# Selective-scan blocks rebuilt: state rows by (n, batch), C as TensorE weights, decays turned by transposes, dt·x by a broadcast DMA, 40-step blocks

## The chip, the cores and the metric

One NeuronCore of a Trainium2 chip (trn2) runs the whole program. The metric is device time in microseconds (us), the lower the better. TensorE is called PE, VectorE DVE, ScalarE ACT, GpSimd POOL; SP issues the DMAs.

## The reference

Four layers follow each other, each as `x = x + layernorm(layer(layernorm(x)))`, on x of 8 sequences × 1024 steps × 128: a Mamba-2 layer, a two-deep local attention layer, a selective-scan layer, and a mixture of experts. The change touches only the third. Cut to what matters (B = 8, L = 1024, 256 channels d, 16 states n):

```python
xc = silu(causal_conv4(x_branch) + conv_b)          # [B, L, 256]
dt = soft_clamp(softplus(xc @ W_dt.T + b_dt), ...)  # [B, L, 256]
Bp, Cp = xc @ W_B.T, xc @ W_C.T                     # [B, L, 16]
dA = exp(soft_clamp(dt[..., None] * A, -8, 8, 0.5)) # [B, L, 256, 16]
dB = dt[..., None] * Bp[:, :, None, :]
def step(h, inp):                                   # h: [B, 256, 16]
    h = h * dA_t + dB_t * x_t[:, :, None]
    nrm = sqrt(sum(h * h, axis=(1, 2)))
    h = where(t % 10 == 0, h * minimum(20 / (nrm + 1e-8), 1), h)
    y = einsum('bdn,bn->bd', h, C_t) + D_param * x_t
```

Every tenth step the whole state of a sequence is rescaled by its norm, so the scan is 104 segments of 10 steps (the first one padded by 9), each needing the norm at the end of the one before. Then `y * silu(gate)` goes through `W_out`.

## The kernel before

`scan_layer` runs three parts one after the other. `scan_layer_rows` normalises x and leaves it transposed in `xnT`. `scan_layer_blocks` is the scan. `scan_layer_end` adds and normalises. Each engine has its own hand-written instruction list inside a block; they meet only at semaphores (class `Steps`: `mark` counts, `need` waits), so an engine stands still at each wait and everything behind it in its list stands too.

`scan_layer_blocks` works on 52 blocks of 20 steps, that is two segments each. Channels lie on the partitions (256 = K × 128, K = 2). The state of a segment is `state[:, k, seg]`: per partition 256 rows (q, batch, n) of 1 + 10 steps, steps innermost. For one segment:

- ACT makes `decay`: 32 Tanh a block, one for each (q, n), 160 elements each (L1707), then two Exp of 2560 (L1713). The same list holds the softplus, the clamp, and the Silu of the convolution and the gate, in `gates`, `decays`, `softplus`, `out`.
- B and C go to DRAM and come back broadcast to all partitions with one DMA a block (`rep`, L1619).
- DVE writes the scan's input (`inputs`, L1916, two of 1280), runs the scan over 2816 elements (`segment`, L1928), squares and sums the last step (L1931, L1932), and, with the norm from PE (L1795) and POOL (L1655), makes the factor and the next segment's start (`carry`, L1937 to L1942).
- POOL multiplies the state by C (L1659, two of 1280).
- PE adds the 16 states up by 32 products with the identity (`outputs`, L1808), and multiplies by the weights (L1766, L1769, L1783, L1787, L1833).

Of the kernel before, what the change touches and what calls it, by code (L numbers as in the profile page):

```python
# [1479 lines left out]
def scan_layer_blocks(nc, xnT, spread, out_rows, w, const):  # L1480

    NS, K = 16, 2
    ROWS = K * B * NS
# [2 lines left out]
    DT_MID, DT_RAD = (0.1 + 0.001) / 2.0, (0.1 - 0.001) / 2.0  # L1490
# [1048 lines left out]
```

How the kernel before makes its waits and increments, by code:

```python
    def need(self, eng, turn, n):  # L37
        eng.wait_ge(self.sem, turn * self.per + (1 + n))
# [1 line left out]
    def before(self, eng, turn, back, n):  # L40
        eng.wait_ge(self.sem, turn * self.per + (1 + n - back * self.per))
# [158 lines left out]
        @block.sync  # L201
        def _(sp):
            for to, of in loads:
                sp.dma_start(to[:], of).then_inc(loaded_w, 16)
            sp.sem_inc(stored, 1)
            sp.dma_start(xt[:, 0], x_rows[0]).then_inc(loaded, 16)
            xn_ready.need(sp, 0, 1)
            sp.dma_start(xt[:, 1], x_rows[1]).then_inc(loaded, 16)
            def store(seq):
                out_ready.need(sp, seq, C)
                sp.dma_start(o_rows[bass.ds(seq, 1)].squeeze(0), yo[:]).then_inc(stored, 16)
            with sp.Fori(0, B - 2) as seq:
                store(seq)
                sp.dma_start(xt[:, bass.ds(seq % 2, 1)].squeeze(1), x_rows[bass.ds(seq + 2, 1)].squeeze(0)).then_inc(loaded, 16)
            store(B - 2)
            store(B - 1)
            sp.wait_ge(stored, 16 * B + 1)
# [1 line left out]
        @block.gpsimd  # L224
        def _(pool):
            marks = (in_rstd, y_rstd, out_rstd, xdt_ready, xdec_ready, xskip_ready, y3_ready, yg_ready)
            for s in marks:
                pool.sem_inc(s.sem, 1)
            pool.memset(minus_half[:], -0.5).then_inc(pool_own, 1)
            pool.wait_ge(pool_own, 1)
            def inverse_root(var_ready, turn, n, rstd_ready, to, of):
                var_ready.need(pool, turn, n)
```

## Time and profile before

| | us |
|---|---|
| median of 3 runs (5749.13 to 5767.27) | 5749.88 |
| profiled execution: its span, first to last instruction | 5737.1 |
| scan rows, set-up excluded (3237.0 to 3347.3) | 110.3 |
| scan blocks, start to the first scan (3347.3 to 3394.3) | 47.0 |
| scan blocks, first scan to last scan (3394.3 to 5222.1) | 1827.8 |
| scan blocks, after the last scan starts (5222.1 to 5252.1) | 30.0 |

The profiled execution has its span and no time of its own beside it. The median is 12.8 us above that span. Start times in the rows are microseconds from the span's start. A row with "xN" in a timeline is N instructions in a run, from the first one's start to the last one's end. One float32 product is two MATMUL instructions in the trace; a transpose is one. L numbers are lines of the kernel before.

### The profile page before, as it was taken

What the parts mean: (1) busy time and instruction counts of PE and PEld (TensorE: products, weight loads), DVE (VectorE), ACT (ScalarE), POOL (GpSimd) and SP (SyncE); (2) the same over time, 40 slices, a digit from 0 to 9 for tenths busy, and PEclk for the clock granted to TensorE, in tenths of its full rate; (3) what the DMA queues carried; (4) which work ended last, traced back from release to release, by engine and by line L of the source; (5) the groups of instructions that cost most, each with busy time, mean ns of one, the idle gap of its engine ahead of it and who ended that gap; (6) DMA issues with size and microseconds to landing.
All of it is one profiled execution on the core that took longest, in us unless ns stands there. A gap on an engine that the chain in (4) does not pass through costs nothing. (4 is left out here: it accounts for less than half of the span.)

```text
span 5737.1 us, 83736 instructions
## 1 busy us (share of the span) xinstructions
PE 4240.0 (74%) x27706; PEld 3360.8 (59%) x27706; DVE 4150.7 (72%) x7570; ACT 2807.1 (49%) x5996; POOL 2173.8 (38%) x1370
## 2 busy tenths in 40 slices
PE   7888847777777777787777437777777777774587
PEld 4554535555555665565555337776777777774355
DVE  4555466666565666667666559999999999995688
ACT  4444434444444444454444255666666666660122
POOL 2433443333333333333333124444444444442233
PEclk9898878899899998899988767788888787885788
DMA  0000010000000000000000122222222222222200
GB/s 21 7 15 15 4 47 3 10 3 11 3 11 3 4 9 3 10 3 10 3 6 3 39 90 77 76 76 76 76 76 76 76 78 75 76 95 73 69 22 22
DMA packets 170114, 207.98 MB, mean 36 GB/s; under 512 B 50783, under 2 KB 161738, under 8 KB 163083
## 3 DMA queue, kind: packets, MB, share of 16 engines
q1 hardware_dynamic: 169867, 204.61, 10.9%
q8 instruction: 164, 2.69, 0.2%
q14 instruction: 83, 0.68, 0.0%
HBM read 174.10 MB, written 26.30 MB: 35 GB/s over the span
## 5 line engine op out<-in xcount | busy, mean ns | idle before, releaser
L1808 PE MATMUL c_bank<-c_state,c_ident 128*128 128x80 f32 x6528 | 834.3, 290 | 0.0
L1808 PEld LDWEIGHTS c_bank<-c_state,c_ident 128*128 128x128 f32 x6528 | 817.1, 207 | 18.6 <-issue 18.6
L1928 DVE TENSOR_TENSOR_SCAN c_state<-c_decay,c_state 128x2816 f32<-128x2816 f32 x104 | 626.6, 6025 | 21.6 <-ACT c_decay L1713 5.9
L1659 POOL TENSOR_TENSOR c_state<-c_state,c_rep 128x1280 f32<-128x1280 f32 x208 | 625.1, 3025 | 6.8 <-DVE c_state L1928 6.8
L1655 POOL TENSOR_TENSOR c_norm<-c_ssum,c_half_pow 128x8 f32<-128x8 f32 x103 | 238.7, 2317 | 1018.5 <-DVE c_ssum L1922 1018.5
L1707 ACT ACTIVATE c_decay<-c_dt,c_a_scale 128x160 f32<-128x160 f32 x1664 | 538.2, 421 | 5.2
L976 PE MATMUL b_bank<-b_w_qkv,b_hT 128*128 x768 | 438.6, 721 | 38.4 <-issue 24.6
L837 POOL TENSOR_TENSOR b_rstd<-b_var,b_minus_half 128x4 f32<-128x4 f32 x32 | 32.2, 1006 | 1070.1 <-DVE b_var L1136 1070.1
L911 ACT ACTIVATE b_probs<-b_shifted_s 128x512 f32<-128x512 f32 x256 | 161.3, 630 | 548.4 <-DVE b_shifted_s L1226 548.4
L1916 DVE TENSOR_TENSOR c_state<-c_rep,c_dtx 128x1280 f32<-128x1280 f32 x208 | 410.6, 2016 | 10.4 <-DVE c_dtx L1902 7.9
L966 PE MATMUL b_bank<-b_ident,b_rot 128*128 128x128 f32 x1024 | 167.0, 316 | 285.5 <-DVE b_rot L1200 285.5
L832 POOL TENSOR_TENSOR b_inv<-b_ss,b_minus_half 128x16 f32<-128x16 f32 x128 | 371.0, 2898 | 0.0
L1225 DVE TENSOR_REDUCE b_row_max<-b_bank 128x4 f32<-128x512 f32 x256 | 177.1, 692 | 251.5 <-PE b_bank L1000 179.9
L966 PEld LDWEIGHTS b_bank<-b_ident,b_rot 128*128 128x128 f32 x1024 | 133.7, 162 | 370.6 <-issue 352.5
L1795 PE MATMUL c_bank<-c_ssq,c_ones 128*128 128x8 f32 x206 | 52.4, 327 | 370.5 <-DVE c_ssq L1932 370.3
L976 PEld LDWEIGHTS b_bank<-b_w_qkv,b_hT 128*128 128x128 f32 x768 | 171.6, 237 | 239.3 <-issue 239.3
L825 POOL TENSOR_TENSOR b_rot_cos<-b_shifted_s,b_tab_now 128x512 f32<-128x512 f32 x128 | 178.3, 1393 | 342.6 <-ACT b_shifted_s L884 342.6
L1200 DVE TENSOR_TENSOR b_rot<-b_rot_sin,b_inv 128x1024 f32<-128x1024 f32 x128 | 267.6, 2090 | 50.0 <-issue 24.7
L1795 PEld LDWEIGHTS c_bank<-c_ssq,c_ones 128*128 128x128 f32 x206 | 43.7, 264 | 385.1 <-DVE c_ssq L1932 385.1
L1207 DVE TENSOR_REDUCE b_ss<-b_square 128x16 f32<-128x1024 f32 x128 | 156.2, 1220 | 133.0 <-ACT b_square L883 124.5
L1937 DVE TENSOR_SCALAR c_fac<-c_norm 128x8 f32<-128x8 f32 x103 | 239.0, 2321 | 10.0 <-POOL c_norm L1655 10.0
L1766 PE MATMUL c_bank<-c_xnT,c_w_conv 128*128 (+1 forms) x832 | 235.3, 471 | 14.4 <-DVE c_state L1882 14.4
(336 smaller groups left out, 10983.2 us busy)
## 6 DMA issues: line engine op xcount, KB each, us to landing
c_rep<-scan_spread SPq DMA_DIRECT2D x52, 2560.0 KB, 8.8
c_xt<-after_attention SPq DMA_DIRECT2D x16, 512.0 KB, 4.1
scan_out<-c_rows SPq DMA_DIRECT2D x104, 40.0 KB
a_xt<-in_x SPq DMA_DIRECT2D x8, 512.0 KB, 4.8
after_mamba<-a_yo SPq DMA_DIRECT2D x8, 512.0 KB, 3.5
b_xt<-after_mamba SPq DMA_DIRECT2D x8, 512.0 KB, 5.4
after_attention<-b_last_rows SPq DMA_DIRECT2D x8, 512.0 KB, 3.5
scan_rows<-c_xn SPq DMA_DIRECT2D x8, 512.0 KB, 3.9
```

Of the source, the lines that this page charges most:

```text
L832: inv_ready.mark(pool.tensor_tensor(inv[:, c % 2].rearrange("p a h -> p (a h)"), ss[:, c % 2].rearrange("p a h -> p (a h)"), minus_half[:] ...
L966: ins = pe.transpose(bank[6 + a][:, j * P:(j + 1) * P], rot[:, c % 2, a, 2 * j:2 * j + 2].rearrange("p h e -> p (h e)"), ident[:])
L976: ins = pe.matmul(bank[3 * (c % 2) + j][:], hT[:, c * P:(c + 1) * P], w_qkv[:, bass.ds(depth, 1), j].squeeze(1), start=True, stop=True)
L1200: rot_ready.mark(dve.tensor_tensor(rot[:, c % 2].rearrange("p a h e -> p (a h) e"), rot_sin[:, c % 2].rearrange("p a h e -> p (a h) e"), w ...
L1655: norm_ready.mark(pool.tensor_tensor(norm[:], ssum[:], half_pow[:], ALU.pow))
L1659: ins = pool.tensor_tensor(h, h, rep[:, k, 1, :, seg], ALU.mult)
L1707: ins = act.activation(d6[:, :, q, :, n, 1:1 + SEG], dt[:, q].rearrange("p b (s t) -> p s b t", s=2), ACT.Tanh, scale=a_scale[:, q, n:n + 1])
L1766: pe.matmul(bank[0][:, q * B * (1 + BLK):(q + 1) * B * (1 + BLK)], w_conv[:, j, q], xnT[:, :, bass.ds(blk * BLK + j, 1 + BLK)], start=(j = ...
L1808: pe.matmul(to, ident[:], s6[:, q, n, :, 0:SEG], start=(n == 0), stop=False)
L1916: ins = dve.tensor_tensor(to, rep[:, k, 0, :, seg], wide(dtx[:, k, q, :, seg * SEG:(seg + 1) * SEG], 2, [P, B, NS, SEG]), ALU.mult)
L1928: scan_ready.mark(dve.tensor_tensor_scan(h, decay[:, k, seg].rearrange("p r t -> p (r t)"), h, 0.0, ALU.mult, ALU.add))
L1937: own(dve.tensor_scalar(fac[:], norm[:], 1e-8, None, ALU.add))
```

## The change

The scan blocks are rewritten; the other layers are as they were.

- Blocks are 40 steps, 26 of them, four segments each; still 104 segments of 10.
- The state's partitions are (n, batch) = 16 × 8, its 256 rows are the channels d. `state` and `decay` stay [128, 256, 1 + 10], steps innermost, so two neighbours in d are 11 floats (44 bytes) apart.
- Tanh still has channels on partitions: 8 a segment, 320 elements each (`tanhs`), into `th` [.., n, b, 40 steps]. PE turns each step by transposes (`decays_in`, 20 a segment) whose weights read `th` with 160 bytes between neighbours. ACT's Exp reads the turned values from PSUM, 2 steps at a time (512 elements), and writes `decay` with 44 bytes between neighbours (`exps`, 5 a segment).
- dt·x is made on POOL, turned on PE, copied by ACT, written to DRAM (80 KB) and read back broadcast to the 16 n (1280 KB a segment), three segments ahead. B is copied into PSUM.
- `inputs` is two products on DVE (1024 and 1536 elements), one operand in SBUF, one in PSUM, written with 44 bytes between neighbours.
- The norm: one Square on ACT with its sum, one product on PE, a maximum on DVE, one power and one product on POOL.
- C is placed by POOL into weights `cpad`, and `outputs` is 10 float32 products of 256 columns, in three groups of 32, 32 and 16 output rows; the product on POOL over the whole state and the 32 identity products are gone. y is then copied by DVE, turned back on PE with the D term (`turn_y`), gated and projected, 80 tokens at a time.
- `xnT` goes through DRAM; the 8352-element memset of it (L1440) goes, one store a sequence comes.

The diff, cut: what stands on PE, ACT, POOL and DVE for one segment s of block blk.

```diff
-BLK = 2 * SEG
+BLK = 4 * SEG
...
+            def factor(blk, s):
+
+                if not there(blk, s + 1):
+                    return
+                over_ready.wait(pool, blk, s + 1)
+                carried.wait(pool, blk, s)
+                fac_ready.mark(pool.tensor_tensor(fac[:], over[:], minus_half[:], ALU.pow))
+                fac_ready.wait(pool, blk, s + 1)
+                mm_y.wait(pool, blk, s)
+                carried.mark(pool.tensor_tensor(state[:, (s + 1) % 2, :, 0], state[:, s % 2, :, SEG],
+                                                fac[:, 0:1].to_broadcast([P, K * P]), ALU.mult))
...
+            def exps(blk, s):
+                if not there(blk, s):
+                    return
+                scanned.wait(act, blk, s - 1)
+                for p in range(NP):
+                    t_tanh.wait(act, blk, s * NP + p + 1)
+                    exp_read.mark(act.activation(decay[:, s % 2, :, 1 + PAIR * p:1 + PAIR * (p + 1)].rearrange("p d t -> p t d"),
+                                                 tan_bank[(s + p) % 2][:].rearrange("p (t d) -> p t d", t=PAIR), ACT.Exp, scale=16.0))
...
+            def square(blk, s):
+                if not there(blk, s + 1):
+                    return
+                scanned.wait(act, blk, s + 1)
+                sq_ready.mark(act.activation(squares[:], state[:, s % 2, :, SEG], ACT.Square, scale=1.0 / 20.0, accum_out=ssq[:, 0:1]))
...
+                for s in range(SEGS):
+                    nxt, at = (s + 1) // SEGS, 8 * ((s + 1) % SEGS)
+
+                    def some(lo, hi):
+                        tanhs(blk + 1 + nxt, (j + 1 + nxt) % 2, at + lo, at + hi)
+
+                    exps(blk + nxt, (s + 1) % SEGS)
+                    if s == 2:
+                        softplus(blk + 2)
+                        for q in range(K):
+                            x_in(blk + 3, (j + 3) % RING, q)
+                        gate_in(blk + 3, (j + 3) % RING, 0)
+                        clamp_tanh(blk + 2, j % 2)
+                    some(0, 3)
+                    if s == 0:
+                        bc_in(blk + 2)
+                    dtx_rows_in(blk, s + 3)
+                    out(blk, s - 3)
+                    if s == 2:
+                        gate_in(blk + 3, (j + 3) % RING, 1)
+                    some(3, 6)
+                    square(blk, s)
+                    some(6, 8)
...
+            def decays_in(blk, k, s):
...
+                for p in range(NP):
+                    exp_read.wait(pe, blk, s * NP + p - 1)
+                    to = tan_bank[(s + p) % 2][:].rearrange("p (t q d) -> p t q d", t=PAIR, q=K)
+                    for t in range(PAIR):
+                        for q in range(K):
+                            ins = pe.transpose(to[:, t, q], th[:, k, q, :, :, s * SEG + PAIR * p + t].rearrange("p n b -> p (n b)"), ident[:])
+                    t_tanh.mark(ins)
...
+            def outputs(blk, s):
...
+                scanned.wait(pe, blk, s + 1)
+                cpad_ready.wait(pe, blk, s + 1)
+                yrow_ready.wait(pe, blk, s)
+                for i in range(4):
+                    for g in range(3):
+                        t = 4 * g + i
+                        if t < SEG:
+                            m = 32 if g < 2 else 16
+                            ins = pe.matmul(y_dtx[32 * g:32 * g + m, 0:K * P], cpad[:, s % 2, t, 0:m], state[:, s % 2, :, t],
+                                            start=(i == 0), stop=(i == (3 if g < 2 else 1)))
+                mm_y.mark(ins)
...
+            def turn_y(blk, j, s):
...
+                    pe.matmul(yT_ps[:, q, 0:TOK], yrow[:, q * P:(q + 1) * P], ident[:, 0:TOK], start=True, stop=False)
+                    ins = pe.matmul(yT_ps[:, q, 0:TOK], d_diag[:, q], xc[:, j, q, :, s * SEG:(s + 1) * SEG].rearrange("p b t -> p t b"),
+                                    start=False, stop=True)
...
+                for s in range(SEGS):
+                    nxt, prev = (s + 1) // SEGS, -1 if s == 0 else 0
+                    decays_in(blk + nxt, (j + nxt) % 2, (s + 1) % SEGS)
+                    if s == 0:
+                        for m in range(K):
+                            project_dt(blk + 2, (j + 2) % RING, m)
+                    elif s == 2:
+                        project_gate(blk + 3, (j + 3) % 2, 0)
+                    outputs(blk, s - 1)
+                    if s == 0:
+                        project_bc(blk + 2, (j + 2) % RING)
+                    turn_dtx(blk, s + 3)
+                    late = -1 if s < 2 else 0
+                    turn_y(blk + late, (j + late) % RING, (s - 2) % SEGS)
+                    project_out(blk, s - 3)
+                    if s == 1:
+                        for q in range(K):
+                            project_x(blk + 3, (j + 3) % 2, q)
+                    elif s == 2:
+                        project_gate(blk + 3, (j + 3) % 2, 1)
+                    norms(blk, s)
...
+            def inputs(blk, j, s, part):
...
+                at = j * BLK + s * SEG
+                u_ready.mark(dve.tensor_tensor(state[:, s % 2, :, 1 + lo:1 + hi].rearrange("p d t -> p t d"), dtx_rep[:, s % 2, lo:hi],
+                                               wide(b_of[:, at + lo:at + hi], 2, [P, hi - lo, K * P]), ALU.mult))
...
+                for s in range(SEGS):
+                    nxt = (s + 1) // SEGS
+                    scan(blk, s)
+                    inputs(blk + nxt, (j + nxt) % RING, (s + 1) % SEGS, 0)
+                    excess(blk, s)
+                    inputs(blk + nxt, (j + nxt) % RING, (s + 1) % SEGS, 1)
+                    lagging(blk, j, s)
+                    if s == 0:
+                        argument(blk + 2)
```

ACT, one block of before: the list from the load ahead of the convolution's Silu. `c_soft` is the argument of softplus, `c_bank` PSUM.

```order
L1685 ACT_TABLE_LOAD
L1685 ACTIVATE c_xc<-c_bank,c_conv_b 128x168 x2
L1687 ACTIVATE c_sg<-c_bank 128x320
L1695 ACTIVATE c_soft<-c_soft,c_dt_shift 128x320
L1699 ACTIVATE c_dt<-c_soft,c_dt_mid 128x320
L1707 ACTIVATE c_decay<-c_dt,c_a_scale 128x2x8x10 x32
L1713 ACT_TABLE_LOAD
L1713 ACTIVATE c_decay<-c_decay 128x256x10 x2
L1721 ACTIVATE c_bc<-c_bank 16x160
L1722 ACTIVATE c_bc<-c_bank 16x160
L1725 ACTIVATE c_soft<-c_soft 128x320
L1726 ACT_TABLE_LOAD
```

ACT in the changed kernel, the segment s = 2 of a block, the only one with this extra work. `c_tan` holds the turned Tanh.

```order
L1861 ACTIVATE c_decay<-c_tan 128x2x256 x5
L1830 ACTIVATE c_soft<-c_soft 128x640
L1832 ACT_TABLE_LOAD
L1832 ACTIVATE c_soft<-c_soft 128x640
L1808 ACT_TABLE_LOAD
L1808 ACTIVATE c_xc<-c_in,c_conv_b 128x328 x2
L1816 ACTIVATE c_sg<-c_in 128x320
L1838 ACTIVATE c_soft<-c_soft,c_dt_shift 128x640
L1841 ACTIVATE c_dt<-c_soft,c_dt_mid 128x640
L1851 ACTIVATE c_th<-c_dt,c_a_scale 128x320 x3
L1870 ACTIVATE c_dtxT<-c_y_dtx 80x256
L1878 ACTIVATE c_rows<-c_mix 80x128
```

The three table loads a block stay three but a block is now four segments, not two. Ahead of the copy of `c_rows`, which waits for PE, stand five Exp, three Tanh and the copy of `c_dtxT`; behind it three Tanh and then the Square that the norm needs.

PE before, from the norm of a block's second segment to its next `outputs`.

```order
L1795 MATMUL c_bank<-c_ssq,c_ones 128x8
L1766 MATMUL c_bank<-c_xnT,c_w_conv 128x168 x8
L1769 MATMUL c_bank<-c_xnT,c_w_gate 128x160 x2
L1833 MATMUL c_bank<-c_w_out,c_yg 80x128 x4
L1808 MATMUL c_bank<-c_state,c_ident 128x80 x16
L1809 MATMUL c_bank<-c_xc,c_d_diag 128x80
L1808 MATMUL c_bank<-c_state,c_ident 128x80 x16
L1809 MATMUL c_bank<-c_xc,c_d_diag 128x80
```

PE in the changed kernel, a segment without projections (s = 3); the third to fifth rows of `outputs` are left out.

```order
L1994 MATMUL c_tan<-c_ident,c_th 128x128 x20
L2019 MATMUL c_y_dtx<-c_state,c_cpad 32x256 x2
L2019 MATMUL c_y_dtx<-c_state,c_cpad 16x256
...
L2019 MATMUL c_y_dtx<-c_state,c_cpad 32x256 x4
L2004 MATMUL c_y_dtx<-c_ident,c_dtx 80x128 x2
L2032 MATMUL c_mix<-c_ident,c_yrow 128x80
L2033 MATMUL c_mix<-c_xc,c_d_diag 128x80
L2032 MATMUL c_mix<-c_ident,c_yrow 128x80
L2033 MATMUL c_mix<-c_xc,c_d_diag 128x80
L2043 MATMUL c_mix<-c_w_out,c_yg 80x128 x2
L2052 MATMUL c_mix<-c_ssq,c_same_b 128x1
```

The norm's product (`c_ssq`) now stands last in each segment, behind the transposes, the output products, the turn of y and the projection; before it stood first.

## Rows read from the trace of the kernel before

**Rows 1.** The page, first row

```profile
span 5737.1 us, 83736 instructions
```

**Rows 2.** Windows: length, busy of each engine (xcount), granted clock, DMA share, GB/s

```profile
3347.30:3394.30 47.00, 19.61 (x92) 16.61 (x92) 8.19 (x24) 25.44 (x54) 0.10 (x1) 0.68 0.26 84
3394.30:5222.10 1827.80, 1383.64 (x9298) 1300.20 (x9298) 1692.42 (x1282) 1145.84 (x2393) 854.85 (x309) 0.81 0.21 76
5222.10:5252.10 30.00, 21.02 (x110) 19.95 (x109) 8.06 (x7) 0.76 (x2) 5.77 (x2) 0.67 0.02 5
```

**Rows 3.** Timeline of DVE, one block: start, us, line, shape, xcount

```profile
4203.12 6.02 DVE L1928 TENSOR_TENSOR_SCAN c_state<-c_decay,c_state 128x2816 f32<-128x2816 f32 x1
...
4210.81 2.89 DVE L1916 TENSOR_TENSOR c_state<-c_rep,c_dtx 128x1280 f32<-128x1280 f32 x2
...
4219.92 6.03 DVE L1928 TENSOR_TENSOR_SCAN c_state<-c_decay,c_state 128x2816 f32<-128x2816 f32 x1
...
4228.55 5.40 DVE L1916 TENSOR_TENSOR c_state<-c_rep,c_dtx 128x1280 f32<-128x1280 f32 x2 [0.25 <-DVE c_dtx L1902]
...
4237.75 6.02 DVE L1928 TENSOR_TENSOR_SCAN c_state<-c_decay,c_state 128x2816 f32<-128x2816 f32 x1
```

**Rows 4.** POOL groups: xcount | busy us, mean ns | idle before

```profile
L1659 POOL TENSOR_TENSOR c_state<-c_state,c_rep 128x1280 f32<-128x1280 f32 x208 | 625.1, 3025 | 6.8 <-DVE c_state L1928 6.8
...
L837 POOL TENSOR_TENSOR b_rstd<-b_var,b_minus_half 128x4 f32<-128x4 f32 x32 | 32.2, 1006 | 1070.1 <-DVE b_var L1136 1070.1
```

**Rows 5.** Timeline of PE in the scan blocks, at full clock

```profile
4204.85 3.73 PE L1808 MATMUL c_bank<-c_state,c_ident 128*128 128x80 f32 x32
...
4234.59 1.10 PE L1833 MATMUL c_bank<-c_w_out,c_yg 128*80 128x128 f32 x8 [1.64 <-DVE c_yg L1954]
```

**Rows 6.** Timeline of PE in attention: transposes, half-width products, the next row

```profile
2997.72 0.60 PE L1012 MATMUL b_bank<-b_ident,b_probs 128*128 128x128 f32 x4
2998.25 0.69 PE L1025 MATMUL b_bank<-b_v_own,b_probsT 128*64 128x65 f32 x16
2998.86 1.16 PE L1046 MATMUL b_bank<-b_w_o,b_rot 128*128 x8
```

**Rows 7.** Timeline of PE in the expert layer: 512 columns; the next start

```profile
5380.66 1.88 PE L2289 MATMUL d_bank<-d_xnT,d_w 128*128 128x512 f32 x4
5382.38 1.95 PE L2300 MATMUL d_bank<-d_w,d_hid 128*128 128x128 f32 x16
```

**Rows 8.** ACT groups: xcount | busy us, mean ns | idle before

```profile
L1707 ACT ACTIVATE c_decay<-c_dt,c_a_scale 128x160 f32<-128x160 f32 x1664 | 538.2, 421 | 5.2
L1713 ACT ACTIVATE c_decay<-c_decay 128x2560 f32<-128x2560 f32 x104 | 237.5, 2332 | 0.6
...
L895 ACT ACTIVATE b_probsT<-b_bank 128x512 f32<-128x512 f32 x256 | 148.5, 580 | 4.2 <-PE b_bank L1012 4.2
...
L1713 ACT ACT_TABLE_LOAD x51 | 65.4, 1283 | 0.9
...
L335 ACT ACTIVATE a_sq<-a_yg 128x256 f32<-128x256 f32 x64 | 26.8, 418 | 56.0 <-POOL a_yg L263 52.4
```

**Rows 9.** Timeline of PE late in the scan blocks, after a wait

```profile
5205.22 7.04 PE L1808 MATMUL c_bank<-c_state,c_ident 128*128 128x80 f32 x32
```

**Rows 10.** Windows: late L1808 work; PE behind a wait

```profile
5205.30:5212.20 6.90, 6.90 (x34) 6.90 (x34) 0.00 (x0) 0.00 (x0) 0.00 (x0) 0.50 0.00 0
...
4227.00:4233.00 6.00, 5.85 (x22) 5.60 (x22) 5.65 (x7) 2.22 (x3) 5.02 (x3) 0.56 0.00 0
```

**Rows 11.** Tile c_state and line L567: ns min/median/max, first and last start

```profile
L1931 DVE TENSOR_TENSOR c_sq<-c_state x104: 605/610/640, 3400.3 to 5228.1; 128x256 f32<-128x256 f32 x104
L1942 DVE TENSOR_TENSOR c_state<-c_state,c_fac x103: 606/617/634, 3410.5 to 5221.4; 128x256 f32<-128x256 f32 x103
...
L567 DVE TENSOR_TENSOR a_state<-a_state,a_e_tot x64: 416/417/418, 62.7 to 705.5; 64x256 f32<-64x256 f32 x64
```

**Rows 12.** The page, DMA issues: xcount, KB each, us to landing

```profile
c_rep<-scan_spread SPq DMA_DIRECT2D x52, 2560.0 KB, 8.8
```

More of the change, by code:

```diff
@@ L1591, in there, with turns, run, block_there @@
-        def there(blk):
+        def turns(step):
+            def run(eng):
+                for n in range(HEAD):
+                    step(n, n % RING)
+                with eng.Fori(0, (BLOCKS - HEAD - TAIL) // RING) as four:
+                    for j in range(RING):
+                        step(four * RING + (HEAD + j), (HEAD + j) % RING)
+                for n in range(BLOCKS - TAIL, BLOCKS):
+                    step(n, n % RING)
+            return run
+        def block_there(blk):
             return not isinstance(blk, int) or 0 <= blk < BLOCKS
-        def is_last(blk, back=0):
-            return isinstance(blk, int) and blk == BLOCKS - 1 - back
@@ new lines, in _ @@
+            for n in range(3):
+                for q in range(K):
+                    x_in(n, n, q)
+                for q in range(K):
+                    gate_in(n, n, q)
+            for n in range(2):
+                bc_in(n)
+                softplus(n)
+                clamp_tanh(n, n)
+            for s in range(3):
+                dtx_rows_in(0, s)
+            tanhs(0, 0, 0, K * NS)
+            tanhs(1, 1, 0, 8)
+            exps(0, 0)
+            turns(step)(act)
+            for s in range(3):
+                out(BLOCKS, s - 3)
@@ L1984, in first @@
-            def first(ins):
-                first_own.need(dve, 0, first_own.mark(ins))
-            argument(0)
-            argument(1)
-            times_x(0, 0)
-            first(dve.memset(dtx[:, 0, :, :, 0:PAD], 0.0))
-            inputs(0, 0, 0, first)
-            turns(dve, step)
-            gate(BLOCKS - 1, (BLOCKS - 1) % RING)
+                    mm_dt.wait(dve, blk, q + 1)
+                    soft_raw.mark(dve.tensor_scalar(soft[:, q], in_bank[q][:, 0:B * BLK].rearrange("p (b t) -> p b t", b=B),
+                                                    b_dt[:, q:q + 1], 80.0, ALU.add, ALU.min))
@@ L1997, in scan_layer_end @@
+            for n in range(2):
+                argument(n)
+            for part in range(NU):
+                inputs(0, 0, 0, part)
+            turns(step)(dve)
+            for s in range(2):
+                lagging(BLOCKS, BLOCKS % RING, s)
 def scan_layer_end(nc, x_in, rows_in, out_rows, x_out, w, const):
```

793 lines of the change are left out of this document (430 added, 363 removed).

## Prediction

> **What bounds the kernel now.** I read the page first for the span, 5737.1 us [rows 1]. The timed median, 5749.9, is 12.8 above it; the sum below is made on the span and carries the 12.8. The windows by stage come next: between the first and the last scan lie 1827.8 us, 103 steps from scan to scan, 17.75 each. In them DVE is busy 1692 us (93%), PE 1384, ACT 1146, POOL 855; the granted clock is 0.81 [rows 2]. The timeline of DVE shows what fills it: a block of two segments is 34.6 us from scan to scan; the scan takes 6.02, its input products 2.89 where DVE is alone and 5.40 where they meet POOL's [rows 3]. POOL needs 3.0 us for each of its products of 1280 [rows 4]. So a segment is DVE's list, stretched by POOL; PE and ACT have room.
>
> **The new lists.** DVE keeps the scan, 6.0. Its inputs have 2560 elements as before, one operand in PSUM, and POOL's long products are gone: 2.9 by the row without them. The norm's maximum, the copy and gate of y and the softplus argument are some 1.1. Sum 10.0 a segment, so DVE stops being the bound, and the question is PE and ACT.
>
> PE, at full clock. An instruction of 80 columns costs 3.73/32 = 0.117, one of 128 costs 1.10/8 = 0.137 [rows 5]. Four transposes take 0.53, from their start to the next row's; the 16 products behind them, alternately in the upper and lower half of the output rows, take 0.61 [rows 6]. 512 columns cost 1.72/4 = 0.43, so 256 cost 0.215 and 320 or 328 cost 0.27 [rows 7]. The 16 half-width ones of 65 columns would be 0.87 at that rate; 0.61 is 0.70 of it, so neighbours in other output rows overlap. For `outputs`, 20 instructions of 256 columns in three groups of rows: 4.3 one after another, 3.0 at that ratio. I take 3.0.
>
> ACT. An Exp of 512 from PSUM is 0.6 (the copy L895: 0.58). A Tanh of 160 occupies 538.2/1664 = 0.32, an element 237.5/104/2560 = 0.89 ns, so a Tanh of 320 is 0.47; a load is 1.28; Square of 256 is 0.42, I take 0.6 with its sum [rows 8].
>
> **The loop that sets the pace.** It is read from the two lists. In each segment ACT's copy of the rows waits for PE's `project_out` of the same segment; behind it stand three Tanh and the Square; PE's norm product, last in its segment, waits for that Square; and the next transposes stand behind the norm. So most of PE's list and half of ACT's are in series. A segment without extras (s = 3), in us from PE's first transpose:
>
> - Exp and transposes hand two PSUM banks to and fro: 0.6 + 0.1 + 0.53 + 0.1 for two Exp, 0.67 each (0.1 a handover, my estimate). The first starts at 0.6, the fifth ends at 3.9; PE is done at 3.3.
> - `outputs` to 6.3, two transposes of dt·x 6.6, turn of y (8 × 0.117) 7.5, projection (4 × 0.137) 8.1.
> - ACT: rows copied 8.5, three Tanh 9.9, Square 10.5; PE: norm 11.0.
>
> s = 0 adds 8 instructions of 320 and 4 of 328 columns ahead of the projection, 3.2: 14.2. s = 1 has 16 of 328 columns ahead of the norm, 4.4: PE reaches it at 12.5, ends at 12.9, so 2.5 of the 4.4 fill the wait. s = 2: ACT has, behind the Exps, four passes of 640 elements (3.1), two loads (2.6), three Silu (1.4) and own waits (0.2): 7.3, so 11.2; three Tanh, two copies, a little later the gate: 13.7; three Tanh 15.1, Square 15.7, norm 16.1. s = 3 then starts late by the last load (Exps at 15.7 + 0.9 + 1.3 = 17.9 instead of 16.7): 12.2. Four segments: 14.2 + 12.9 + 16.1 + 12.2 = 55.4, 13.85 each.
>
> **The clock.** In s = 2 PE waits 7 us. After a wait of 6 us the rows show a granted clock of 0.56 for the next 6; and 32 instructions that take 3.73 at full clock take 7.04 at 0.50, the lower level of 1.2 GHz [rows 9, 10]. So I charge 2.5 a block for transposes and outputs at half clock: 14.45 a segment.
>
> **What costs nothing.** The carry (maximum 0.2, power at most 1.0 by L837's four elements, product 0.6 at L1659's rate, handovers 0.3) and the scan, 8.1 in all, run from one norm to 1.8 before the next Square. POOL's small products may hold the scan up, as the 5.40 shows for the inputs, by 1.4 at most (480 elements); the 1.8 covers it, and without that cover the excess goes into each segment. DVE's list, 10.0, has 4 to spare.
>
> **Strides, the open price.** Neighbours in d now lie 44 bytes apart for Exp's writes, DVE's input writes, Square, the moving side of `outputs`, and 160 bytes for the transposes' weights. The trace has such access only on DVE: 256 elements, 44 bytes apart, take 0.61 (read) or 0.62 (read and written) against 0.42 side by side, 0.75 ns more an element [rows 11]. Lower bound for PE and ACT: nothing. Upper bound: 0.75 ns everywhere: Exp 0.98, four transposes 0.91, `outputs` +3.8, Square +0.2, DVE +1.9 (11.9, still hidden). Redone, the plain segment is: fifth Exp 6.2, transposes 5.2, outputs 12.0, projection 13.8, norm 16.8; the block 20.0 + 18.6 + 18.6 + 18.0 = 75.2, 18.8 a segment, 19.1 with the clock. For ACT I take the lower end, since its only long strided access is a write, and DVE's row with a strided write (0.617) costs no more than the one with two strided reads (0.610). For PE I take it too, less surely: its products of 80 columns in runs of 10 elements keep a pace of 0.117 [rows 5], but no row has a jump at every element. What I take may be wrong by the whole distance, and rivals 2 and 3 hold that.
>
> The Trainium skill, Advanced Engine Details and Errata, section Memory Cachelines, says that accesses which each go to another 16-byte line of SBUF pay a penalty. By that rule, trace agrees for DVE: 0.61 against 0.42; for PE and ACT no row here shows it. If it holds there at DVE's price the segment is the 19.1 above, against the 14.45 of my sum.
>
> **Data and ends.** The broadcast moves 1280 KB a segment; before it is 2560 KB for two and lands in 8.8 us [rows 12]. It is issued three segments ahead and its buffer comes free two ahead, over 20 us: hidden. The rows stage loses a memset and must let one more store land: −4. The start grows from 47.0 [rows 2]: 40 Tanh of 0.47 (18.6) in place of 32 of 0.32 (10.3), projections of three 40-step blocks, two softplus of double size: +30. The tail of 30.0 loses two rounds of 32 identity products at half clock: −13. Together +13, all three estimates.
>
> **Sum.** 103 × (14.45 − 17.75) = −340; −340 + 13 = −327 on the span: 5737 − 327 = 5410; +12.8: 5423. I say 5420.
>
> **Rivals.**
> 1. More overlap than 0.70 in `outputs`, and shorter queues. The three groups of rows at once would be 4.3/3 = 1.4, 1.6 less in the three segments where PE is in the loop: 1.2 a segment, 5300; with ACT's Tanh also hidden, down to 12.5 a segment, 5220. The floor is DVE's 10.0: 4965. For it: 0.61 for 16. Against: a product is two instructions in one group. In the Trainium skill, TensorE: Matmul & The Clock Gate, section on small matmuls, three tiles of 32 outputs are given as 2.38 times faster; 4.3/2.38 = 1.8 would give 5330. No row here has three groups. Chance 0.17.
> 2. The stride is paid in part (Exp's writes, or half of PE's reads): 15.3 to 17.2 a segment, 5510 to 5705. Chance 0.20.
> 3. Slower: PE's reads and ACT's writes pay 0.75 ns or more an element, in series as above. At 19.1 a segment: 5750 + 103 × 1.35 + 13 = 5900; with no overlap in `outputs` 6030. It decides once the loop grows by 3.2 over my 14.45, for example `outputs` at 6.2 instead of 3.0. For it: DVE's rows. Against: PE's pace is slower to begin with. Chance 0.18.
> 4. The segment gets shorter in work but the waits eat it, within 0.3% (17 us, about what a measurement can tell from no change): 0.04.
>
> **Numbers.** My forecast (loop at 13.8 to 15.2, 5360 to 5500) has 0.41; rivals 0.17, 0.20, 0.18, 0.04. Faster 0.78, same 0.04, slower 0.18. The likeliest gives the time, 5420. The range leaves out most of the slower case and the fastest tail: 5210 to 5790.
>
> **What the profile after will show.** Right: scan to scan 14 to 15 us on average, 11 to 12 in s = 3, 16 in s = 2; PE's norm product waiting for ACT's Square in three of four segments; DVE's longest idle ahead of the scan, released by POOL's carry; Exp near 0.6, twenty transposes within 3.5, `outputs` about 3.0; three table loads a block. Wrong: Exp near 1.0 or `outputs` above 5 (strides), `outputs` under 2 (more overlap), the scan or POOL's products at double length (their shared access to memory), a wait of DVE's inputs for the DMA. What would make the forecast wrong is, above all, the price of strides on PE and ACT.

## The result, and the profile after

The changed kernel takes 5575.2 us (median of 4 runs, 5566.5 to 5580.6) against 5750.5 before: a ratio of 0.969, interval 0.967 to 0.972. Forecast was 5420, range 5210 to 5790. So it is faster and inside the range, but it won 175 us where 330 were forecast: the time lies above the 5360 to 5500 of the forecast itself, in the band of rival 2 (5510 to 5705). The profiled run is one of 5574.1 us.

First the page of the changed kernel: its span, and the costliest groups of the scan (line, engine, output and inputs, count, busy us, mean ns of one, idle time of the engine ahead and what ended it).

```profile
span 5572.3 us, 79288 instructions
L2141 DVE TENSOR_TENSOR_SCAN c_state<-c_decay,c_state 128x2816 f32<-128x2816 f32 x104 | 624.9, 6008 | 11.1 <-ACT c_decay L1861 11.1
L1861 ACT ACTIVATE c_decay<-c_tan 128x512 f32<-128x512 f32 x520 | 525.0, 1098 | 136.2 <-PE c_tan L1994 135.6
L1994 PE MATMUL c_tan<-c_ident,c_th 128*128 128x128 f32 x2080 | 474.7, 391 | 126.0 <-ACT c_decay L1861 88.4
L2147 DVE TENSOR_SCALAR c_over<-c_mix 128x1 f32<-128x1 f32 x103 | 16.4, 159 | 377.5 <-PE c_mix L2052 377.5
L2052 PE MATMUL c_mix<-c_ssq,c_same_b 128*128 128x1 f32 x206 | 49.9, 311 | 259.7 <-ACT c_squares L1884 259.7
```

The scans, at 6.0 us, wait for next to nothing. Most of VectorE's idle time, 377.5 us, stands ahead of the maximum over the norm, which waits for TensorE's norm product, and that product waits 259.7 us for ScalarE's Square. An Exp takes 1098 ns, where the sum had 600. Now two of the windows of [rows 2], up to the first scan and from the first to the last (busy us of PE, PEld, DVE, ACT, POOL, then granted clock, DMA share, GB/s):

```profile
3347.30:3425.70 78.40, 34.27 (x114) 20.76 (x114) 9.87 (x21) 46.37 (x80) 4.22 (x9) 0.67 0.37 85
3425.70:5072.10 1646.40, 1275.36 (x6460) 781.17 (x6461) 1189.76 (x688) 1197.55 (x1997) 289.80 (x407) 0.81 0.42 92
```

Against [rows 2], the start is 31.4 us longer (78.4 for 47.0; forecast +30, −4 for the rows), and 103 steps from scan to scan take 1646.4 for 1827.8: 15.98 us each, 17.75 before, 14.45 forecast. The spans differ by −164.8; the loop gives −181.4 of it, all that lies around it +16.6 (forecast +13). So the miss is in the loop: 103 × 1.53 = 158 us. VectorE fell from 93% busy to 72%, ScalarE rose from 63 to 73, TensorE is at 77: none is full, and the loop of waits sets the pace, as the prediction said.

Where in a segment it is, TensorE's timeline shows (start, duration, line, tiles, count, idle time ahead and its releaser). Segment 0 starts with its transposes at 4201.02, 1 at 4218.68, 2 at 4234.27, 3 at 4251.82:

```profile
4200.57 0.59 PE L2052 MATMUL c_mix<-c_ssq,c_same_b 128*128 128x1 f32 x2 [2.35 <-ACT c_squares L1884]
4201.02 1.95 PE L1994 MATMUL c_tan<-c_ident,c_th 128*128 128x128 f32 x8
4206.50 2.73 PE L1972 MATMUL c_in<-c_xc,c_w_dt 128*128 128x320 f32 x8
4209.16 3.77 PE L2019 MATMUL c_y_dtx<-c_state,c_cpad 128*32 128x256 f32 x20
4212.74 1.28 PE L1981 MATMUL c_in<-c_xc,c_w_bc 128*32 128x328 f32 x4
...
4218.23 0.58 PE L2052 MATMUL c_mix<-c_ssq,c_same_b 128*128 128x1 f32 x2 [2.43 <-ACT c_squares L1884]
4218.68 1.95 PE L1994 MATMUL c_tan<-c_ident,c_th 128*128 128x128 f32 x8
4224.30 3.79 PE L2019 MATMUL c_y_dtx<-c_state,c_cpad 128*32 128x256 f32 x20
...
4229.70 4.59 PE L1945 MATMUL c_in<-c_xb,c_w_conv 128*128 128x328 f32 x16
4234.13 0.28 PE L2052 MATMUL c_mix<-c_ssq,c_same_b 128*128 128x1 f32 x2
4234.27 1.13 PE L1994 MATMUL c_tan<-c_ident,c_th 128*128 128x128 f32 x8
...
4250.84 0.59 PE L2052 MATMUL c_mix<-c_ssq,c_same_b 128*128 128x1 f32 x2 [5.52 <-ACT c_squares L1884]
4251.82 1.97 PE L1994 MATMUL c_tan<-c_ident,c_th 128*128 128x128 f32 x8 [0.39 <-ACT c_th L1851]
4257.47 3.79 PE L2019 MATMUL c_y_dtx<-c_state,c_cpad 128*32 128x256 f32 x20
...
4265.39 0.59 PE L2052 MATMUL c_mix<-c_ssq,c_same_b 128*128 128x1 f32 x2 [2.35 <-ACT c_squares L1884]
4265.84 1.95 PE L1994 MATMUL c_tan<-c_ident,c_th 128*128 128x128 f32 x8
```

The segments take 17.7, 15.6, 17.6 and 14.0 us; forecast at full clock 14.2, 12.9, 16.1 and 12.2. From the first transpose to the work behind the last one it takes 5.5 and 5.6 us in segments 0 and 1, forecast 3.3. The waits for the Square, 2.35, 2.43 and 5.52 and none in segment 1, are where they were expected. And eight transposes take 1.95 to 1.97 us in segments 0, 1 and 3, but 1.13 in 2. The granted clock in these stretches of transposes (0, 1, 2, 3):

```profile
4201.00:4206.40 5.40, 4.82 (x21) 3.81 (x22) 5.21 (x5) 4.39 (x5) 1.77 (x3) 0.50 0.17 38
4218.70:4224.30 5.60, 5.02 (x22) 3.68 (x22) 5.45 (x7) 4.42 (x5) 1.79 (x3) 0.50 0.34 88
4234.30:4239.20 4.90, 3.71 (x23) 2.70 (x23) 4.76 (x5) 4.22 (x5) 1.77 (x3) 1.00 0.18 33
4251.80:4257.40 5.60, 4.99 (x20) 3.73 (x20) 5.60 (x4) 5.22 (x5) 1.69 (x3) 0.50 0.35 86
```

ScalarE's timeline in segment 0 shows the Exps in pairs of 2.02 us, and its idle time:

```profile
4202.15 2.02 ACT L1861 ACTIVATE c_decay<-c_tan 128x512 f32<-128x512 f32 x2 [0.73 <-PE c_tan L1994]
4204.46 2.02 ACT L1861 ACTIVATE c_decay<-c_tan 128x512 f32<-128x512 f32 x2 [0.28 <-PE c_tan L1994]
4206.74 1.08 ACT L1861 ACTIVATE c_decay<-c_tan 128x512 f32<-128x512 f32 x1 [0.27 <-PE c_tan L1994]
4207.62 1.42 ACT L1851 ACTIVATE c_th<-c_dt,c_a_scale 128x320 f32<-128x320 f32 x3
4214.15 0.43 ACT L1824 ACTIVATE c_bc<-c_in 32x328 f32<-32x328 f32 x1 [5.11 <-PE c_in L1981]
4215.92 0.27 ACT L1878 ACTIVATE c_rows<-c_mix 80x128 f32<-80x128 f32 x1 [1.05 <-PE c_mix L2043]
4216.09 1.45 ACT L1851 ACTIVATE c_th<-c_dt,c_a_scale 128x320 f32<-128x320 f32 x3
4217.45 0.64 ACT L1884 ACTIVATE c_squares<-c_state 128x256 f32<-128x256 f32 x1
```

### The profile page after: what moved, and what is told of

Its sections match the earlier page's. It is cut to its first block and busy times, and to the rows that moved or that the text cites. A ratio compares the mean times of both kernels' runs of the same rounds, so it can differ in the third digit from the quotient of the medians.

```text
span 5572.3 us, 79288 instructions
## 1 busy us (share of the span) xinstructions
PE 4142.0 (74%) x24862; PEld 2840.7 (51%) x24862; DVE 3641.1 (65%) x6975; ACT 2881.9 (52%) x5628; POOL 1619.4 (29%) x1474
## 5 line engine op out<-in xcount | busy, mean ns | idle before, releaser
L2141 DVE TENSOR_TENSOR_SCAN c_state<-c_decay,c_state 128x2816 f32<-128x2816 f32 x104 | 624.9, 6008 | 11.1 <-ACT c_decay L1861 11.1
L1861 ACT ACTIVATE c_decay<-c_tan 128x512 f32<-128x512 f32 x520 | 525.0, 1098 | 136.2 <-PE c_tan L1994 135.6
L2133 DVE TENSOR_TENSOR c_state<-c_dtx_rep,c_b_of 128x1024 f32<-128x1024 f32 x208 | 508.0, 2443 | 95.3 <-PE c_y_dtx L2019 78.6
L1994 PE MATMUL c_tan<-c_ident,c_th 128*128 128x128 f32 x2080 | 474.7, 391 | 126.0 <-ACT c_decay L1861 88.4
L1994 PEld LDWEIGHTS c_tan<-c_ident,c_th 128*128 128x128 f32 x2080 | 359.3, 214 | 220.7 <-ACT c_decay L1861 180.1
L1851 ACT ACTIVATE c_th<-c_dt,c_a_scale 128x320 f32<-128x320 f32 x832 | 403.5, 548 | 0.0
L2019 PE MATMUL c_y_dtx<-c_state,c_cpad 128*32 128x256 f32 (+1 forms) x2080 | 392.7, 626 | 4.4 <-DVE c_yrow L2154 4.4
L1768 POOL TENSOR_TENSOR c_cpad<-c_spot,c_bcs 128x320 f32<-128x320 f32 x104 | 109.8, 1056 | 804.5 <-PE c_y_dtx L2019 804.5
L2147 DVE TENSOR_SCALAR c_over<-c_mix 128x1 f32<-128x1 f32 x103 | 16.4, 159 | 377.5 <-PE c_mix L2052 377.5
L2052 PE MATMUL c_mix<-c_ssq,c_same_b 128*128 128x1 f32 x206 | 49.9, 311 | 259.7 <-ACT c_squares L1884 259.7
L1081 PE MATMUL b_bank<-b_w,b_hT 128*128 x512 | 212.8, 503 | 15.3 <-ACT b_hT L920 15.3
```

The costliest lines, as they stand in the source:

```text
L1081: pe.matmul(to, hnT[:, c * P:(c + 1) * P], w1[:, bass.ds(depth, 1), j].squeeze(1), start=True, stop=False)
L1851: ins = act.activation(th[:, k, q, m], dt[:, k, q], ACT.Tanh, scale=a_scale[:, q, m:m + 1])
L1861: exp_read.mark(act.activation(decay[:, s % 2, :, 1 + PAIR * p:1 + PAIR * (p + 1)].rearrange("p d t -> p t d"), tan_bank[(s + p) % 2][:].r ...
L1994: ins = pe.transpose(to[:, t, q], th[:, k, q, :, :, s * SEG + PAIR * p + t].rearrange("p n b -> p (n b)"), ident[:])
L2019: ins = pe.matmul(y_dtx[32 * g:32 * g + m, 0:K * P], cpad[:, s % 2, t, 0:m], state[:, s % 2, :, t], start=(i == 0), stop=(i == (3 if g < 2 ...
L2133: u_ready.mark(dve.tensor_tensor(state[:, s % 2, :, 1 + lo:1 + hi].rearrange("p d t -> p t d"), dtx_rep[:, s % 2, lo:hi], wide(b_of[:, at ...
```

## Experiments

Theory: the 158 us are the price of steps in memory that the sum left out, on the Exps' writes and on the moving side of `outputs`, and the lower clock comes on top. Rivals: latency between the two engines in place of the step; VectorE's strided inputs; or ScalarE's order of work alone. Ratios are to the kernel before on the same chip; what an edit won is the difference of its ratio to 0.969, times 5750, good to some 20 us. The expectations count from 5575 us; the kernel before took 5738 to 5741 us on the chips of these runs, 10 to 12 less than above, and the changed kernel was not run there. The pace is from the first to the last of the 104 scans of its profile, by 103. It is that of one execution on such a chip, in 1, 3, 5 and 7 the fastest of four (6 to 14 us under the median), so a gain by pace tends to come out larger than one by ratio.

**1. Exps that write side by side.**

```
-  act.activation(decay[:, s % 2, :, 1 + PAIR * p:1 + PAIR * (p + 1)].rearrange("p d t -> p t d"),
-                 tan_bank[(s + p) % 2][:].rearrange("p (t d) -> p t d", t=PAIR), ACT.Exp, scale=16.0)
+  act.activation(decay[:, s % 2].rearrange("p d t -> p (d t)")[:, PAIR * K * P * p:PAIR * K * P * (p + 1)],
+                 tan_bank[(s + p) % 2][:], ACT.Exp, scale=16.0)
```

> Each Exp writes its 512 decays of a row side by side, not 44 bytes apart; the zero column of the decay tile is left out and the scan gets the decays in another order, so the numbers are wrong and their times stand. Theory (the step between written elements costs ScalarE the 0.35 to 0.5 us by which my 0.6 missed): an Exp takes 0.6 to 0.65 us from start to start where TensorE keeps ahead. In segment 2, where four transposes take 0.56 us, the phase of five falls from 4.9 to about 3.1 us; in the others four transposes take 0.98 us at clock 0.50 and become the bound, so 5.6 falls to about 5.3 us. Sum 0.3 x 3 + 1.8 = 2.7 us per block, 70 us: 5505. If with the Exps off the path the clock rises too, up to 4 x 1.8 us per block, 5390. Rival A (the Exp's 1.09 us is latency between TensorE and ScalarE, not writing): the two on ScalarE in a row stay at 0.95 us apart, time unchanged, 5575. Rival B: the phase is not on the path: Exps 0.6 us and time unchanged.

Measured: 5461.7 us, 0.952 (0.949 to 0.956), 97 us won; pace 14.65. The Exp group and a timeline of the Exps of the segment with TensorE at clock 1.00:

```profile
L1861 ACT ACTIVATE c_decay<-c_tan 128x512 f32<-128x512 f32 x520 | 300.8, 597 | 182.0 <-PE c_tan L1994 178.9
4204.66 1.09 ACT L1861 ACTIVATE c_decay<-c_tan 128x512 f32<-128x512 f32 x2
```
```profile
4191.15 4.74 PE L1994 MATMUL c_tan<-c_ident,c_th 128*128 128x128 f32 x20 [0.40 <-ACT c_th L1851]
...
4203.71 0.38 PE L2052 MATMUL c_mix<-c_ssq,c_same_b 128*128 128x1 f32 x2 [2.35 <-ACT c_squares L1884]
4203.96 1.12 PE L1994 MATMUL c_tan<-c_ident,c_th 128*128 128x128 f32 x8
...
4206.71 0.71 PE L1994 MATMUL c_tan<-c_ident,c_th 128*128 128x128 f32 x4 [0.19 <-ACT c_decay L1861]
```

An Exp takes 597 ns, the 0.6 of the sum; two take 1.09 where they took 2.02. So from start to start it is 0.49 for 0.94, and the step costs 0.45 us per Exp, 0.88 ns an element. Rival A (latency) and B (off the path) are out. The phase of transposes now takes 3.3 us where the clock is 1.00 (4203.96 to about 4207.3), just the forecast, and 4.7 where it is near 0.50: that much of the 5.5 is the clock. 97 us were won where 70 were expected; in the block shown segment 0's phase also ran at clock 1.00 (eight transposes in 1.12 us, not 1.95), which the expectation held possible.

**2. Exps that write pairs.** The same operands with `"p (t d) -> p d t"` on the read and no turn on the write.

> Each Exp goes over the same 512 elements with channel outer and step inner, so it writes pairs of 8 bytes side by side and reads its PSUM bank at a step of 1024 bytes; the result is the same. Theory 1 (each separate piece of the write costs): half as many pieces, the extra 0.35 to 0.4 us halves: an Exp 0.8 us, the segment 2 phase 0.9 us shorter and the others about 0.3: 1.8 us per block, 47 us: 5530. Theory 2 (each written element at another 64-byte place costs by itself, next to its neighbour or not, or the read of PSUM with a large step costs as much): nothing won, 5575, or up to 0.5 us per Exp lost, 5575 + 520 x 0.5 = 5835 at most.

Measured: 5487.7 us, 0.957 (0.953 to 0.960), 72 won; pace 15.12.

```profile
L1861 ACT ACTIVATE c_decay<-c_tan 128x512 f32<-128x512 f32 x520 | 382.2, 756 | 160.5 <-PE c_tan L1994 147.2
```

756 ns: of the 501 ns between single elements and side by side, pairs save 342, two thirds. The 159 ns left may be the pieces of the write, the read of PSUM with its step of 1024 bytes, or both; this run changed both and does not tell them apart. Theory 1 had the sign, and too little of it.

**3. Three Tanhs earlier.**

```
-                    some(0, 3)
+                    some(0, 6)
...
-                    some(3, 6)
                     square(blk, s)
```

> ScalarE does the three Tanhs of 320 elements that stand between its copy of the output rows and its Square ahead of its copy of dt x instead, where it is idle for 1.85 to 5.1 us in segments 0, 1 and 3. Theory (the chain row copy, Tanhs, Square, norm product, next transposes ends the segment): the 1.45 us of the three Tanhs leave it in segments 0 and 3, where TensorE waits 2.4 us for the squares; nothing in segment 1, which has no such wait, nor in 2, where ScalarE has no idle time: 2.9 us per block, 75 us: 5500. If the shorter wait leaves TensorE's clock at 1.00 in the transposes that follow, up to 0.8 us more in each of the two, 5460. Rival (the squares wait for the scan, not for ScalarE's place in its order): the same wait moves to the scan and the time stays within 0.3%, 5560 to 5590.

Measured: 5457.8 us, 0.952 (0.949 to 0.956), 98 won; pace 14.80.

```profile
4206.59 0.38 PE L2051 MATMUL c_mix<-c_ssq,c_same_b 128*128 128x1 f32 x2 [0.99 <-ACT c_squares L1884]
4206.83 1.12 PE L1993 MATMUL c_tan<-c_ident,c_th 128*128 128x128 f32 x8
...
4221.10 0.38 PE L2051 MATMUL c_mix<-c_ssq,c_same_b 128*128 128x1 f32 x2 [1.07 <-ACT c_squares L1884]
4221.35 1.83 PE L1993 MATMUL c_tan<-c_ident,c_th 128*128 128x128 f32 x8
```

Both waits fell by 1.36, as by the theory, 71 us in all; behind the first the clock stayed at 1.00, behind the second the eight still take 1.83. So the loop is the one the prediction named: rows copy, Tanhs, Square, norm. It left a gain that ScalarE's order alone gives.

**4 to 7. The moving side of `outputs`.** Four kernels around one statement: side by side with the transposes' weights (4), side by side alone (5), and the order of the three column groups one after another instead of in turn, with the step (6) and without (7).

```
-  pe.matmul(y_dtx[...], cpad[:, s % 2, t, 0:m], state[:, s % 2, :, t],
+  pe.matmul(y_dtx[...], cpad[:, s % 2, t, 0:m],                              # 4, 5, 7
+            state[:, s % 2].rearrange("p d t -> p (d t)")[:, t * K * P:(t + 1) * K * P],

-  for i in range(4):
-      for g in range(3):
+  for g in range(3):                                                         # 6, 7
+      for i in range(4):
```

> TensorE reads side by side what it reads with a step in the changed kernel: the 128x128 weights of the transposes (160 bytes from column to column) and the 256 moving columns of the output products (44 bytes apart). The wrong elements go in, so the numbers are wrong, their times stand. Theory (these steps cost TensorE nothing): four transposes stay at 0.56 us at clock 1.00, ten outputs' twenty instructions at 3.72 us, time 5575 within 0.3%. Rival (the step of 44 bytes costs the moving side): the outputs fall from 3.72 towards the 3.0 us that I took, 0.7 us per segment and no wait in between, 104 x 0.7 = 73 us: 5502. Rival (weights' step costs): four transposes fall below 0.50 us and the segment 2 phase with them.

> Only the output products read 256 state values side by side, in turn over the three column groups as in the changed kernel; the transposes are as there. The wrong values are summed, the times stand. Theory (the 118 us that both side by side readings won together come from the outputs alone, 3.77 to 1.92 us where the clock is 1.00 and to 3.1 to 3.4 where it is 0.50): 5458 to 5470. Rival (the transposes' weights pay too, 0.71 against 0.66 us for four of them): about 10 to 40 us of the 118 are missing, 5480 to 5500.

> The ten output products of a segment go column group by column group, not in turn over the three; the result is the same. Theory (since the side by side reading took 1.92 us at clock 1.00 and the reading 44 bytes apart 3.77 us at any clock, it is the moving read at 0.73 ns an element, 20 x 256 of them, that sets the 3.77 us, and no overlap of groups): 3.77 us stays, 5575 within 0.3%. Rival (groups overlap, as my factor 0.70 had it): twenty one after the other take the 4.3 us that I worked out for full clock, up to 8 at 0.50; 0.55 us in each of 104 segments, 57 us: 5632 or more.

> The output products read side by side and go column group by column group; wrong values are summed, the times stand. With the step and in turn a segment's twenty take 3.77 us, with the step and group by group 5.59, side by side and in turn 1.92 at clock 1.00. Theory (the groups overlap in any case, the step costs on top): one after the other side by side they take the 4.3 us of my working at clock 1.00 and more at 0.50, so 0.5 us or more per segment over the changed kernel: 5630 or more. Rival (4.3 was itself too high, the products side by side run at 256 columns in 0.107 us and two instructions each): 2.2 to 2.6 us at clock 1.00, double at 0.50, below the changed kernel: 5480 to 5530.

Measured: 4: 5457.9 us, 0.951 (0.948 to 0.954), pace 14.84. 5: 5462.2, 0.953 (0.950 to 0.955), 14.84. 6: 5682.9, 0.990 (0.986 to 0.994), 17.00. 7: 5510.7, 0.961 (0.958 to 0.963), 15.41. The twenty products of a segment at clock 1.00, in turn without the step (5), group by group with it (6) and without it (7):

```profile
4239.06 1.92 PE L2019 MATMUL c_y_dtx<-c_state,c_cpad 128*32 128x256 f32 x20
```
```profile
4230.23 5.55 PE L2019 MATMUL c_y_dtx<-c_state,c_cpad 128*32 128x256 f32 x20
```
```profile
4201.49 2.82 PE L2019 MATMUL c_y_dtx<-c_state,c_cpad 128*32 128x256 f32 x20
```

With the changed kernel's 3.77 that is a square: taking turns brings 5.55 to 3.77 with the step (0.68) and 2.82 to 1.92 without (0.68); the step doubles the time either way. Two expectations were wrong: in kernel 6, that the read alone sets 3.77, for the groups do overlap; and in 7 the price of 4.3, where 2.82 was measured. (The 5.59 us that the expectation of 7 quotes is a set whose granted clock was 0.72 on average.) The step in the weights of the transposes moves no pace: 4 and 5 have the same. It is not quite nothing, as the shortest weight load falls from 185 to 137 ns and the row of four transposes from 0.71 to 0.66 us.

In the loop the clock is back at 1.00 when these products start, or comes back among them. The last set of experiment 3, with the step, and that of kernel 5, without it, ran at clock 0.50 throughout; under each row stands its window (length, busy of each engine, granted clock):

```profile
4950.88 3.79 PE L2018 MATMUL c_y_dtx<-c_state,c_cpad 128*32 128x256 f32 x20 [3.35 <-DVE c_yrow L2153]
4950.88:4954.67 3.79, 3.79 (x21) 1.39 (x21) 3.79 (x2) 0.00 (x0) 0.00 (x0) 0.50 0.00 0
```
```profile
4953.56 3.63 PE L2019 MATMUL c_y_dtx<-c_state,c_cpad 128*32 128x256 f32 x20 [3.77 <-DVE c_yrow L2154]
4953.56:4957.19 3.63, 3.63 (x21) 1.56 (x21) 3.63 (x2) 0.00 (x0) 0.00 (x0) 0.50 0.00 0
```

With the step they take at 0.50 what they take at 1.00; without it 3.63 for 1.92.

**8. VectorE's inputs side by side.**

```
-  dve.tensor_tensor(state[:, s % 2, :, 1 + lo:1 + hi].rearrange("p d t -> p t d"), dtx_rep[:, s % 2, lo:hi], ...
+  dve.tensor_tensor(dtx_rep[:, s % 2, lo:hi], dtx_rep[:, s % 2, lo:hi], ...
```

> VectorE's products of dt x and B are written side by side, over dt x itself, not 44 bytes apart into the state tile, which starts at 0.5 everywhere; so the scans go without their inputs, the numbers are wrong, and the times stand. Theory (VectorE's 4.9 us of these products lie beside other work): each block of 1024 goes from 1.97 to about 1.1 us and of 1536 from 2.90 to 1.6, and the time stays within 0.3%, 5560 to 5590. Rival (they are on the path where a scan waits for them): up to 1 us per segment, 5470.

Measured: 5589.9 us, 0.974 (0.971 to 0.976); pace (5086.1 − 3440.0)/103 = 15.98, the changed kernel's own. The first scan is 14 us later, in part by the larger memset. VectorE's products of 1024 and 1536:

```profile
4211.56 1.22 DVE L2133 TENSOR_TENSOR c_dtx_rep<-c_dtx_rep,c_b_of 128x1024 f32<-128x1024 f32 x1 [1.46 <-PE c_y_dtx L2019]
4216.35 1.75 DVE L2133 TENSOR_TENSOR c_dtx_rep<-c_dtx_rep,c_b_of 128x1536 f32<-128x1536 f32 x1
```

They fall from 1.97 and 2.90, that is 0.73 and 0.75 ns an element, the 0.75 of [rows 11]; and the loop does not move. Hidden, as forecast.

**9 to 12. Towards a faster kernel.** These compute what the changed kernel computes. 9 has edits 2 and 3. 10 has 3 and deals the 32 Tanhs of a block 14, 8, 0 and 10 to segments 0 to 3, since ScalarE is idle for 5.1 us in 0 and full in 2; 12, 6, 0 and 8 of them stand ahead of the copy of dt x. 11 has all of it. 12 also squares ahead of the copy of the rows. The edit, cut:

```
-                    nxt, at = (s + 1) // SEGS, 8 * ((s + 1) % SEGS)
+                    nxt, (at, to) = (s + 1) // SEGS, ((10, 24), (24, 32), (32, 32), (0, 10))[s]
...
+                    square(blk, s)                          # 12, from behind out and gate_in
                     out(blk, s - 3)
```

> The two correct edits together: Exps that write pairs, and the three Tanhs ahead of the copy of dt x; the result is the same. Won alone: 88 and 118 us. Theory (they shorten two different waits of a segment, that of TensorE's transposes for the Exps and that of the norm product for the squares): the sum, 5575 - 206 = 5369. Rival (part of what each won is TensorE's clock at 1.00 in the same transposes, which can be won once): 20 to 50 us less of it, 5390 to 5420.

> As the kernel with the three Tanhs ahead of the copy of dt x, and the 32 Tanhs of a block go 14, 8, 0 and 10 to segments 0 to 3, where they went 8 to each; the result is the same. Theory (segment 2 ends with ScalarE, 16.65 us busy of 17.55): its 8 Tanhs, 3.8 us, leave the 5.5 us wait of the norm product, 26 x 3.8 = 99 us; segment 0 takes six more in its 5.1 us of idle time, and segment 3 two more at nothing: 5458 - 99 = 5359, and 20 us less if the clock stays at 1.00 in the transposes behind the shorter wait. Rival (segment 2 is as long by the chain of scan, carry and outputs): 1 us or less won there, 5430 to 5460. Rival 2 (ScalarE gets full in segment 0): longer than 5460.

> All correct edits together: Exps that write pairs, the three Tanhs early, and the Tanhs 14, 8, 0 and 10 to the segments; the result is the same. By the sum of the theories: 5369 - 99 = 5270. Rival (with shorter ScalarE work another engine ends the segments: TensorE has 12.4 us of work per segment, DVE 11.6): not under 12.7 us per segment with TensorE as it stands, 5235; and where each segment keeps 1 to 2 us of waits, 5300 to 5400.

> All correct edits so far (pairs written by the Exps, Tanhs 14, 8, 0 and 10, the early ones ahead), and ScalarE squares the last state ahead of its copy of the output rows, where it is idle for 0.9 to 1.05 us in segments 0, 1 and 3; the result is the same. Theory (the norm product now waits 1.0 us in segments 0 and 3 and 2.5 in 2 for rows copy and Square after each other): 1.0 us out of each of the three, 78 us: 5302 - 78 = 5224, and 15 to 40 us less where the clock then stays at 1.00 in the next transposes. Rival (the scan ends too late for an earlier Square, so ScalarE stands waiting for it and the rows come late): 5290 to 5320.

Measured: 9: 5375.6 us, 0.936 (0.932 to 0.940), pace 13.96. 10: 5384.4, 0.938 (0.934 to 0.941), 14.07. 11: 5302.5, 0.923 (0.919 to 0.927), 13.24. 12: 5263.4, 0.917 (0.914 to 0.919), 12.91. In 9 the two gains, 72 and 98, add up: 190 by the ratio, and by pace 0.86 and 1.18 us a segment, together 2.02. In 10 the Tanhs of segment 2 give 83 of the 99 us more. 12 won 34 of 78; its norm product shows why:

```profile
4202.85 0.35 PE L2052 MATMUL c_mix<-c_ssq,c_same_b 128*128 128x1 f32 x2 [2.30 <-ACT c_rows L1878]
...
4214.18 0.35 PE L2052 MATMUL c_mix<-c_ssq,c_same_b 128*128 128x1 f32 x2 [0.46 <-ACT c_rows L1878]
...
4227.46 0.35 PE L2052 MATMUL c_mix<-c_ssq,c_same_b 128*128 128x1 f32 x2 [0.53 <-ACT c_rows L1878]
```

It now waits for the copy of the rows, whose bank it shares, 0.5 us in place of 1.0, and 2.3 in place of 2.5 in segment 2, where ScalarE is still last. That is 1.3 us a block, the 34 us. Kernel 12 is the fastest, 8.3% below before and 5.4% below the change.

## Why the prediction was right in sign and short in size

- **What bounds it: right.** VectorE stops being the bound and the loop through rows copy, Tanhs, Square and norm product takes over; edit 3 shows it by moving one piece of it. One detail missed: the idle time of VectorE stands ahead of the norm's maximum (377.5 us), not of the scan (11.1).
- **The step that failed: "For ACT I take the lower end".** It argued from VectorE that a strided write costs nothing extra on ScalarE. Side by side an Exp is 597 ns, with the step 1098, and 0.94 from start to start: nearly the 0.98 of the upper bound. Undoing it alone wins 97 us by the ratio; by pace it goes from 15.98 to 14.65, 137 us of the 158, against 14.45 forecast. The outcome is rival 2, with 15.98 in its 15.3 to 17.2 a segment, and the prediction itself had named an Exp near 1.0 as the sign of being wrong.
- **`outputs` at 3.0: 3.77.** The factor for overlap was right (0.70; 0.68 measured). The 4.3 that it multiplied was not: 2.82 without the step, 5.55 with it; why 256 columns take 0.14 us here and not the 0.215 read from [rows 7] was not found. Two errors partly cancelled, and 0.77 us per segment were left. Segment 2 gains nothing when these products get faster (from its first transposes to those of segment 3 it takes 17.55 us in the changed kernel and 17.56 in kernel 5), so that is some 60 us at most, 78 × 0.77, in the other three. With the Exps' 97 to 137 us it covers the 158 or somewhat more; the two steps were not undone together, so how the miss divides stays open. The lower end on PE (no price) was wrong too: 0.53 ns an element, against 0.75 at the upper end.
- **The clock: understated.** It charged 2.5 us a block, for the wait of segment 2 alone. The rows show 0.50 behind the two waits of 2.4 us as well, so in three of four segments. It slowed the transposes and not `outputs`, which takes the same time at either level. Part of it hides behind the slow Exps: without those the phase is 4.7 us at the lower level and 3.3 at 1.00.
- **DVE's inputs: right**, upper bound paid (4.9 for 4.8), all of it hidden (experiment 8). **Weights of the transposes: right**, nothing in the pace.
- **Tanh 0.47, loads 1.28, Square 0.64 and 0.19, the carry** (power 0.54 for at most 1.0, product 0.76 for 0.6)**: right.** Segment 2's 7.3 of other work on ScalarE: 7.0. **Ends: right**, +16.6 for +13. **The broadcast: right**, 8.4 us to landing, and VectorE waits for it once, 16.2 us ahead of the first inputs, and never in the loop.
- **Rival 3** (slower) asked for the full price on both, in series. TensorE's part came to +2.7 of the +3.8 for groups one after another, and with the overlap `outputs` stood only 0.8 over my 3.0; ScalarE's came in nearly full, and the whole miss, both in it, is 1.5 a segment where 3.2 decide. **Rival 1** wanted more overlap than 0.70, and there was none, with or without the step. The 1.92 without the step lies nearer to its 1.4 than to my 3.0 because one product is cheaper than the 0.215 taken, not because more of them overlap.

The Trainium skill, Advanced Engine Details and Errata, section Memory Cachelines, puts a penalty on accesses that each go to another 16-byte line. The trace agrees for ScalarE's writes, at 0.88 ns an element, for TensorE's moving reads, at 0.53 with the groups apart, and for VectorE, at 0.73 to 0.75. Elements written in pairs paid at most a third of it on ScalarE. The weights' reads at 160 bytes lengthened their loads but not the pace. The section on small matmuls in TensorE: Matmul & The Clock Gate gives three tiles of 32 outputs as 2.38 times faster; here, with groups of 32, 32 and 16 outputs, the gain is 5.55/3.77 = 1.47 and 2.82/1.92 = 1.47, and the measurement decides.
